# A table of counts for the heads with exact codes in the output projection: three in groups 4 to 6, and four slots for dequantised weights

**Profile.** One profiled execution on the slowest core, in us unless ns is written; L12 is line 12 of the kernel. 1 busy time (PEld: TensorE's weight loads), 2 busy tenths in 40 slices (PEclk: granted clock), 3 DMA queues, 4 the chain that ended last, 5 costly groups with the idle time before them and its releaser, 6 DMA issues.

```text
span 184.1 us, 3152 instructions; the slowest of 8 cores (179.8 to 184.1 us)
## 1 busy us (share of the span) xinstructions
PE 164.3 (89%) x928; PEld 106.5 (58%) x928; DVE 154.7 (84%) x356; ACT 112.6 (61%) x248; POOL 106.4 (58%) x103
## 2 busy tenths in 40 slices
PE   6865576789899899999989998999999999999993
PEld 6754134236546456666557655865666645888871
DVE  1887998579988999989999997998859997699961
ACT  3154356948868968889757965986766043271810
POOL 2037499838658899979959995879874000000000
PEclk9999999799999999999999999999999999999999
DMA  5899999925999989999649998997792596000001
...
DMA packets 8512, 42.96 MB, mean 233 GB/s; under 512 B 944, under 2 KB 1328, under 8 KB 4528
## 3 DMA queue, kind: packets, MB, share of 16 engines
...
## 4 chain that ended last, share of the span: by engine, by line
PE 47%; DMA 12%; DVE 8%; issue 4%; POOL 3%; ACT 0%; DVEq 0%; ACTq 0%
PE bank L1135 11%; DMA codes_in<-qkv_codes 7%; PE bank L1023 6%; PE bank L1015 6%; DMA codes_in<-o_codes 5%; PE bank L983 4%; PE bank L1108 4%; PE bank L974 4%; PE bank L992 3%; PE bank L970 3%; POOL codes L427 2%; PE bank L1035 1%; PE bank L1036 1%; DVE w_lo L508 1%; DVE part L778 1%
## 5 line engine op out<-in xcount | busy, mean ns | idle before, releaser
L974 PE MATMUL bank<-xt_hi,codes 128*128 128x512 f16 x60 | 23.3, 388 | 7.9 <-DVE acc L774 2.4
L470 POOL TENSOR_SCALAR probs<-probs,recips 128x128 f32<-128x128 f32 (+3 forms) x32 | 20.6, 649 | 12.5 <-DVE recips L795 12.2
L778 DVE SCALAR_TENSOR_TENSOR part<-bank,scales_sb,part 128x512 f32<-128x512 f32 x32 | 23.9, 746 | 3.9 <-ACT part L633 2.5
L427 POOL TENSOR_SCALAR codes<-codes_in 128x512 f16<-128x512 int32 (+1 forms) x17 | 20.7, 1220 | 9.0 <-DMA codes_in<-qkv_codes 6.6
L983 PE MATMUL bank<-roped 128*128 128x128 f32 (+3 forms) x64 | 23.4, 457 | 0.1
L974 PE MATMUL bank<-xt_lo,codes 128*128 128x512 f16 x60 | 23.2, 387 | 0.0
L662 ACT ACTIVATE swapped<-acc 64x512 f32<-64x512 f32 x32 | 20.1, 629 | 3.6 <-DVE acc L774 2.7
L640 ACT ACTIVATE probs<-probs,lowest 128x128 f32<-128x128 f32 (+3 forms) x32 | 17.9, 561 | 5.7 <-DVE lowest L788 5.4
L605 POOL TENSOR_TENSOR own<-own,scaled_o 128x512 f32<-128x512 f32 x14 | 20.0, 1426 | 1.9 <-DVE scaled_o L821 1.6
L970 PE MATMUL bank<-xt_hi,codes 128*128 128x128 f16 x128 | 17.3, 220 | 3.5 <-POOL codes L427 1.6
L774 DVE SCALAR_TENSOR_TENSOR part<-bank,scales_sb,part 128x128 f32<-128x128 f32 x64 | 18.0, 342 | 1.9 <-ACT part L630 1.0
...
## 6 DMA issues: line engine op xcount, KB each, us to landing
...
```

The lines of the kernel that those rows point to most:

```text
L427: last = ops.tensor_scalar(dst, src, -8.0, 1.0, ALU.add, ALU.mult)
L470: last = ops.tensor_scalar(p, p, by, 1.0, ALU.mult, ALU.mult)
L778: last = nc.vector.scalar_tensor_tensor(out=dst, in0=src[:], scalar=by, in1=so_far, op0=ALU.mult, op1=ALU.add)
L974: last = nc.tensor.matmul(dst[:], wk[:, kb], xx[:, kb], start=xx is xt_hi, stop=xx is xt_lo)
```

**Starting point.**

| | before |
|---|---|
| median of 3 runs (lowest to highest) | 187.09 us (186.69 to 188.51) |
| the profiled execution | 186.22 us |
| span of its slowest core | 184.1 us |
| TensorE busy | 164.3 us (89%) |
| VectorE busy | 154.7 us (84%) |
| ScalarE busy | 112.6 us (61%) |
| GpSimd busy | 106.4 us (58%) |
| mean DMA rate, bytes moved | 233 GB/s, 42.96 MB |

**Reference program.**

```python
def dequant(codes, scales):                      # groups of 128 rows
    return (codes.astype(float32) - 8.0) * repeat(scales, 128, axis=0)

# x: (2, 512, 512); 32 query heads, 8 key/value heads, head size 128
h = layernorm(x)
q, k, v = (h @ dequant(c, s) for c, s in (q_codes_scales, k_codes_scales, v_codes_scales))
q, k = rope(q), rope(k)                          # k, v repeated for 4 query heads each
attn = softmax(q @ k.T * 128 ** -0.5 + causal)
x = x + (attn @ v) @ dequant(o_codes, o_scales)  # o: 4096 x 512
n = layernorm(x); n = n * rsqrt(mean(n * n) + 1e-5) * ln_w
x = x + (silu(n @ gate_w.T) * (n @ up_w.T)) @ down_w.T   # inner size 1792
```

**Change tried.** The constant number of heads with exact codes becomes a table by group: two in groups 0 to 3, three in groups 4 to 6, none in group 7. The ring of tiles for dequantised weights shrinks from six to four. The tiles for exact codes and for the split values are sized for three heads, and the indices follow the table. The order of the steps is another one on every engine; of these the load queue's is shown, the end of GpSimd's, and the part of ScalarE's up to group 1's scores.

```diff
-EXACT = 2
-SCALED = HPG - EXACT
-WEIGHTS = 6
-EXACT_GROUPS = 7
+EXACT = (2, 2, 2, 2, 3, 3, 3, 0)
+WEIGHTS = 4
+EXACT_GROUPS = sum(n > 0 for n in EXACT)
+MOST_EXACT = max(EXACT)
...
 SP_STEPS = in_order("""
-    load_x.0@0 load_x.1@0 load_x.2@0 load_x.3@0 load_small.scales@0 load.K@0 load.Q@0 load.V@0 load.K@2 load.K@1
-    load.Q@1 load_small.rope_k@0 load_small.rope_q@0 load.K@4 load_small.own@0 load_small.mask@0 load.Q@2 load.K@3
-    load.V@1 load.Q@3 load.V@2 load.O@0 load.V@4 load.V@3 load.Q@4 load.O@1 load.Q@5 load.V@5 load.K@5 load.K@6
-    load.Q@6 load.Q@7 load.V@7 load.V@6 load.O@2 load.K@7 load.O@3 load_ffn@2 load.O@4 load_ffn@1 load.O@5 load_ffn@3
-    load.O@6 load.O@7 load_ffn@4""")
+    load_x.0@0 load_x.1@0 load_x.2@0 load_x.3@0 load_small.scales@0 load.K@0 load.Q@0 load.K@2 load.V@0 load.Q@1
+    load.K@1 load_small.rope_k@0 load_small.rope_q@0 load.Q@2 load_small.mask@0 load.V@2 load_small.own@0 load.V@1
+    load.K@3 load.Q@3 load.Q@4 load.O@0 load.V@4 load.V@3 load.K@5 load.K@4 load.Q@5 load.O@1 load.K@6 load.V@6
+    load.V@5 load.O@2 load.Q@6 load_ffn@2 load.O@3 load.Q@7 load.K@7 load.O@4 load_ffn@3 load.V@7 load.O@5 load.O@6
+    load.O@7 load_ffn@1 load_ffn@4""")
...
 POOL_STEPS = in_order("""
...
-    to_own.0@5 to_own.1@5 normed.2@7 normed.1@7 normed.3@7 to_own.0@6 to_own.1@6""")
...
+    to_own.0@5 normed.0@7 to_own.1@5 normed.2@7 normed.3@7 normed.1@7 to_own.2@5 to_own.0@6 to_own.1@6 to_own.2@6""")
 ACT_STEPS = in_order("""
...
-    scaled.V0@0 swap.Q@0 scaled.K0@1 swap.K@0 scaled.Q0@1 exp.0@0 convert.V@1 swap.K@1 scaled.V0@1 copy_v@0 exp.1@0
-    swap.Q@1 exp.2@0 scaled.K0@2 copy_pt.0@0 exp.3@0 convert.V@2 scaled.Q0@2 copy_pt.1@0 swap.K@2 copy_pt.2@0
...
+    scaled.V0@0 swap.Q@0 scaled.K0@1 swap.K@0 scaled.Q0@1 swap.K@1 exp.0@0 convert.V@1 copy_v@0 exp.1@0 scaled.V0@1
+    convert.V@2 exp.2@0 swap.Q@1 copy_pt.0@0 scaled.K0@2 copy_pt.1@0 copy_pt.2@0 scaled.Q0@2 exp.3@0 swap.K@2
...
-            o_exact = early("o_exact", [P, 2, EXACT * HID], F32R)
-            o_hi = early("o_hi", [HD, EXACT * OWN], F32R)
-            o_lo = early("o_lo", [HD, EXACT * OWN], F32R)
+            o_exact = early("o_exact", [P, 2, MOST_EXACT * HID], F32R)
+            o_hi = early("o_hi", [HD, MOST_EXACT * OWN], F32R)
+            o_lo = early("o_lo", [HD, MOST_EXACT * OWN], F32R)
...
         def by_weights(g):
-            return SCALED if g < EXACT_GROUPS else HPG
+            return HPG - EXACT[g]
...
         def exact_at(g):
-            return EXACT * min(max(g, 0), EXACT_GROUPS)
+            return sum(EXACT[:max(g, 0)])
+
+        def exact_heads(tensor, g):
+            return tensor[:, 0:EXACT[g] * OWN].rearrange("p (h t c) -> p t h c", h=EXACT[g], c=OWN_T)
...
             def add_to_own(g, n):
-                i = EXACT * g + n
+                i = exact_at(g) + n
...
             def exact_codes(g):
...
-                nc.scalar.activation(o_exact[:, g % 2], codes_in[:, g % 2, O_AT + SCALED * HID:O_AT + HPG * HID],
+                nc.scalar.activation(o_exact[:, g % 2, 0:EXACT[g] * HID],
+                                     codes_in[:, g % 2, O_AT + by_weights(g) * HID:O_AT + HPG * HID],
                                      ACT.Copy, bias=-8.0).then_inc(exact_set, 1)
...
-                    pe.wait_ge(own_added, EXACT * EXACT_GROUPS)
+                    pe.wait_ge(own_added, sum(EXACT))
```

More of the change, by code:

```diff
@@ L101 @@
-POOL_STEPS = in_order("""
[L102 to L110, removed]
-    to_own.0@5 to_own.1@5 normed.2@7 normed.1@7 normed.3@7 to_own.0@6 to_own.1@6""")
@@ L112 @@
-ACT_STEPS = in_order("""
-    root_x.0@0 root_x.1@0 root_x.2@0 x_hi.0@0 x_hi.1@0 root_x.3@0 x_hi.2@0 x_hi.3@0 scaled.K0@0 scaled.Q0@0
-    scaled.V0@0 swap.Q@0 scaled.K0@1 swap.K@0 scaled.Q0@1 exp.0@0 convert.V@1 swap.K@1 scaled.V0@1 copy_v@0 exp.1@0
-    swap.Q@1 exp.2@0 scaled.K0@2 copy_pt.0@0 exp.3@0 convert.V@2 scaled.Q0@2 copy_pt.1@0 swap.K@2 copy_pt.2@0
[L116 to L128, removed]
@@ new lines @@
+POOL_STEPS = in_order("""
+    convert.K@0 center_x.2@0 convert.Q@0 convert.V@0 convert.Q@1 convert.K@1 convert.K@2 cosine.K@0 cosine.Q@0
+    sine.K@0 rope_sum.K@0 convert.Q@2 cosine.K@1 cosine.Q@1 normed.0@0 normed.1@0 sine.K@1 normed.2@0 rope_sum.K@1
+    cosine.K@2 normed.3@0 convert.Q@3 convert.K@3 cosine.Q@2 sine.K@2 rope_sum.K@2 normed.0@1 normed.2@1 normed.1@1
+    convert.K@4 normed.3@1 convert.Q@4 cosine.Q@3 cosine.K@3 convert.K@5 sine.K@3 rope_sum.K@3 normed.0@2 normed.1@2
+    convert.K@6 normed.2@2 convert.Q@5 to_own.0@0 sine.K@4 cosine.K@4 to_own.1@0 normed.3@2 rope_sum.K@4 normed.0@3
+    to_own.0@1 cosine.Q@4 normed.1@3 cosine.K@5 normed.2@3 sine.K@5 to_own.1@1 normed.3@3 convert.Q@6 normed.0@4
+    rope_sum.K@5 cosine.Q@5 normed.1@4 normed.2@4 to_own.0@2 convert.Q@7 normed.3@4 to_own.1@2 sine.K@6 convert.K@7
+    cosine.Q@6 cosine.K@6 normed.0@5 to_own.0@3 rope_sum.K@6 to_own.1@3 normed.2@5 normed.1@5 sine.K@7 to_own.0@4
+    normed.3@5 to_own.1@4 normed.0@6 cosine.K@7 cosine.Q@7 rope_sum.K@7 normed.2@6 normed.1@6 to_own.2@4 normed.3@6
+    to_own.0@5 normed.0@7 to_own.1@5 normed.2@7 normed.3@7 normed.1@7 to_own.2@5 to_own.0@6 to_own.1@6 to_own.2@6""")
@@ new lines @@
+ACT_STEPS = in_order("""
+    root_x.0@0 root_x.1@0 root_x.2@0 x_hi.0@0 root_x.3@0 x_hi.1@0 x_hi.2@0 x_hi.3@0 scaled.K0@0 scaled.Q0@0
+    scaled.V0@0 swap.Q@0 scaled.K0@1 swap.K@0 scaled.Q0@1 swap.K@1 exp.0@0 convert.V@1 copy_v@0 exp.1@0 scaled.V0@1
+    convert.V@2 exp.2@0 swap.Q@1 copy_pt.0@0 scaled.K0@2 copy_pt.1@0 copy_pt.2@0 scaled.Q0@2 exp.3@0 swap.K@2
+    scaled.V0@2 exp.0@1 exp.1@1 swap.Q@2 copy_pt.3@0 scaled.K0@3 convert.V@3 convert.V@4 exp.2@1 exact@0 scaled.Q0@3
+    exp.3@1 copy_v@1 copy_pt.0@1 copy_o.1@0 swap.K@3 o_hi@0 scaled.V0@3 copy_pt.1@1 copy_pt.2@1 exp.0@2 exp.1@2
+    exact@1 copy_pt.3@1 scaled.K0@4 swap.Q@3 convert.V@5 copy_v@2 exp.2@2 scaled.Q0@4 copy_o.1@1 o_hi@1 copy_pt.0@2
+    swap.K@4 exact@2 copy_pt.1@2 scaled.V0@4 exp.3@2 copy_pt.2@2 exp.0@3 scaled.K0@5 swap.Q@4 convert.V@6 exp.1@3
+    copy_pt.3@2 exp.2@3 scaled.Q0@5 copy_v@3 copy_o.1@2 copy_pt.0@3 swap.K@5 exp.3@3 o_hi@2 exp.0@4 copy_pt.1@3
+    copy_pt.2@3 scaled.V0@5 exact@3 swap.Q@5 scaled.K0@6 copy_pt.3@3 exp.1@4 exp.2@4 copy_v@4 copy_pt.0@4 scaled.Q0@6
+    exp.3@4 o_hi@3 copy_pt.1@4 copy_pt.2@4 copy_o.1@3 swap.K@6 scaled.V0@6 exp.0@5 copy_pt.3@4 exact@4 swap.Q@6
+    scaled.K0@7 exp.1@5 exp.2@5 copy_v@5 o_hi@4 copy_pt.0@5 copy_o.1@4 scaled.Q0@7 swap.K@7 exp.3@5 exact@5
+    convert.V@7 copy_pt.1@5 copy_pt.2@5 exp.0@6 copy_pt.3@5 exp.1@6 scaled.V0@7 swap.Q@7 exp.2@6 o_hi@5 copy_o.1@5
+    exp.3@6 copy_v@6 copy_pt.0@6 exact@6 copy_pt.1@6 exp.0@7 exp.1@7 copy_pt.2@6 copy_pt.3@6 exp.2@7 exp.3@7 o_hi@6
+    copy_o.1@6 copy_v@7 copy_pt.0@7 copy_pt.1@7 copy_pt.2@7 copy_pt.3@7 table.Sqrt@0 copy_o.0@7 copy_o.1@7 z.hi@0
+    split_hi.4@0 y.root@0 table.Silu@0 silu.0@0 h_hi.0@0 silu.1@0 split_hi.6@0 split_hi.7@0 silu.2@0 h_hi.1@0 y.keep@0
+    split_hi.10@0 split_hi.11@0 h_hi.2@0 silu.3@0 h_hi.3@0""")
@@ L129 @@
 DVE_STEPS = in_order("""
-    look.0@0 moment.0@0 variance.0@0 look.1@0 inverse.0@0 moment.1@0 variance.1@0 look.2@0 inverse.1@0 center_x.0@0
-    center_x.1@0 moment.2@0 look.3@0 variance.2@0 moment.3@0 inverse.2@0 scale_up.q@0 variance.3@0 x_lo.0@0
-    inverse.3@0 center_x.3@0 scale_up.kv@0 x_lo.1@0 x_lo.2@0 x_lo.3@0 summed.K1@0 summed.K2@0 summed.K3@0 summed.Q1@0
+    look.0@0 moment.0@0 look.1@0 variance.0@0 moment.1@0 inverse.0@0 variance.1@0 center_x.0@0 look.2@0 inverse.1@0
+    moment.2@0 center_x.1@0 variance.2@0 look.3@0 moment.3@0 inverse.2@0 variance.3@0 x_lo.0@0 inverse.3@0
@@ L133 @@
+    scale_up.q@0 center_x.3@0 scale_up.kv@0 x_lo.1@0 x_lo.2@0 x_lo.3@0 summed.K1@0 summed.K2@0 summed.K3@0 summed.Q1@0
     summed.Q2@0 summed.V1@0 summed.Q3@0 summed.V2@0 summed.V3@0 sine.Q@0 summed.K1@1 summed.K2@1 summed.K3@1
-    rope_sum.Q@0 summed.Q1@1 masked.0@0 summed.Q2@1 recip.0@0 summed.Q3@1 masked.1@0 masked.2@0 summed.V1@1 recip.1@0
-    summed.V2@1 summed.V3@1 masked.3@0 summed.K1@2 recip.2@0 summed.K2@2 sine.Q@1 summed.K3@2 recip.3@0 rope_sum.Q@1
-    summed.Q1@2 summed.Q2@2 summed.Q3@2 masked.0@1 weigh.0@0 summed.V1@2 masked.1@1 summed.V2@2 sine.Q@2 recip.0@1
@@ L137 @@
[L137 to L155, removed]
+    rope_sum.Q@0 summed.Q1@1 masked.0@0 summed.Q2@1 masked.1@0 summed.Q3@1 masked.2@0 recip.0@0 recip.1@0 summed.V1@1
@@ new lines @@
+    summed.V2@1 recip.2@0 summed.V3@1 sine.Q@1 summed.K1@2 summed.K2@2 rope_sum.Q@1 summed.K3@2 masked.3@0 summed.Q1@2
+    recip.3@0 summed.Q2@2 summed.Q3@2 masked.0@1 masked.1@1 summed.V1@2 summed.V2@2 recip.0@1 summed.V3@2 sine.Q@2
+    masked.2@1 summed.K1@3 summed.K2@3 recip.1@1 summed.K3@3 weigh.0@0 rope_sum.Q@2 recip.2@1 masked.3@1 summed.Q1@3
+    weigh.1@0 recip.3@1 summed.Q2@3 masked.0@2 summed.Q3@3 o_lo@0 masked.1@2 summed.V1@3 summed.V2@3 scale_exact.0@0
+    summed.V3@3 recip.0@2 recip.1@2 scale_exact.1@0 summed.K1@4 masked.2@2 summed.K2@4 weigh.0@1 sine.Q@3 summed.K3@4
@@ new lines @@
```

(76 more changed lines are left out.)

**After the run.** Slower: a run takes 1.9% more time than it did.

| | before | after |
|---|---|---|
| median of 5 runs (lowest to highest) | 186.96 us (186.69 to 188.51) | 192.74 us (190.47 to 193.63) |
| ratio, 95% interval | | 1.0188 (1.0125 to 1.025) |
| the profiled execution | 186.22 us | 191.19 us |
| span of its slowest core; mean of the eight | 184.1; 181.5 us | 189.0; 187.7 us |
| start of the second norm, mean of the eight cores | 142.8 us | 148.8 us |

The kernel is slower by 1.9%. In some executions, profiled ones of experiments among them, the granted clock of some cores stood at 0.81 from about 154 us on, inside the feed-forward part, so the ratio leaves those out and the experiments are compared at the start of the second norm, which lies ahead of that. All of the loss is ahead of it too: 6.0 us, against 0.2 us behind it.

A forecast was written before the change was run, and what follows sets the result against it. From 115 us to the second norm the prediction took TensorE, almost solid in the chain of waits, as the bound. Heads -1.2, additions +0.8 and loads -1.1 summed to -1.5 us: 185.6 us, range 182.8 to 189.3 us.

The forecast's parts named there:

- The loads of the new order give 1.1 us back: Load queue: converting V of groups 1 and 2 earlier and loading Q of group 4 sooner returns an estimated 1.1 us.
- The load of 13.7 us in the chain: Chain of waits: a load of codes taking 13.7 us, ahead of which the new order was to put Q of group 4.
- A TensorE microsecond taken out of groups 4 to 6 is worth a microsecond, so the heads save 1.2 us: TensorE from 115 us to the second norm: three heads change from 0.86 to 0.46 us each, 1.2 us less.
- GpSimd's additions cost 0.8 us in front of own: Four additions (5.7 us) behind the last softmax scaling hold up the matmul that adds own; 0.8 us charged.
- The strongest way to the other side: GpSimd's 4.3 us delay softmax scalings and turns of groups 5 to 7: about 189.5 us; slower by over 1% given 0.24.
- Four slots for dequantised weights suffice: Ring of dequantised weights: four slots should be enough, with one such head for each of groups 4 to 6.

**Why the prediction was wrong.**

The forecast was 185.6 us, 0.8% faster; measured was a ratio of 1.0188, slower. **The main cause is the new order of the steps on the engines, not the three heads.** The new order with two heads in place of three began the second norm at 148.7 us, the changed kernel at 148.8, the kernel before at 142.8. One dequantisation stood late in that run; in a cleaner pair, both in a mixed order (that of the kernel before up to 100 us, then the new one), three heads gave 146.2 and two 146.0 us. The heads alone, in the old order, cost 6.0 us too, so the two losses don't add: the new order makes room for the heads and costs as much itself. Most of that arises early: at the first K projection of group 4 the changed kernel is 3.7 us late (64.5 for 60.8 us). With the old order put back up to 100 us it caught up to there, then lost 1.1 us where the two orders were joined, and kept 2.6 us at the second norm. So some 3.7 us belong to the first 100 us and the other 2.3 to the new order behind them.

**The loads of the new order give 1.1 us back: failed, with the wrong sign.** The forecast looked at one long wait of the load queue, 15.2 us for a conversion on ScalarE, and took its removal for a gain. The wait did go (2.5 us in all of 17.8), but the queue stood longer for VectorE's scalings (58.1 for 20.3 us) and GpSimd's conversions (40.7 for 27.9 us), each time on the slowest core. The load of 13.7 us in the chain was Q of group 5, and Q of group 4 stood ahead of it in the old list as well. The new list puts the load of V of group 0 behind one that waits for the first conversion, and K of group 1 behind a load four times as large: V of group 0 landed at 17.1 for 13.7 us, K of group 1 at 22.6 for 16.3 us. Moreover GpSimd's new list has two steps out of turn. It begins with the first conversion, and the normalisation of the third token tile stands behind it for no reason of its own: 11.2 for 9.5 us, the first projections at 13.6 for 11.9 us. And it converts Q of group 1 ahead of K of group 1, so that K waits for Q's load, however early its own codes land. With the normalisation alone put back, the second norm came 1.0 us earlier, since K of group 1 was still projected late (23.8 for 22.4 us in the kernel before); with the first loads of V of group 0 and K of group 1 put back as well, 2.1 us earlier. That is the largest single piece found. The codes of K of group 1 then landed at 16.3 us again, and it was still projected 0.9 us later than in the kernel before, behind the conversion of Q; no run put that step back by itself.

**A TensorE microsecond taken out of groups 4 to 6 is worth a microsecond, so the heads save 1.2 us: failed.** The product is shorter, 0.46 for 0.86 us, as forecast. But exact heads don't follow each other at 0.46 us. Product, VectorE's scaling and the next product take turns on one PSUM bank, at about 1.5 us a head at the end of group 6, and the next group's values wait for the last scaling. So three heads saved nothing against two in the mixed order (146.2 and 146.0 us). In the changed kernel the last values begin 0.14 us after the third scaling ends (142.02 after 141.88 us, means of the cores), and the same distance, 0.14 to 0.15 us, showed in six more kernels with a third head. The new order puts five products whose results nothing uses into that stretch; where they were taken out, the second norm stayed at 146.2 us, and the wait they had filled came out as 0.44 us of idle TensorE or more. The row of a product gives its price in a stream, not that of the turn it has to wait for.

**GpSimd's additions cost 0.8 us in front of own: failed in this order.** GpSimd's last addition ended at 143.75 us, and the product that needs all of them (own) began at 144.29 us, directly behind the values. The new order does make room for them. In the old one they cost dearly: three heads in the lists of the kernel before gave 6.0 us, nearly all in the last 30, with VectorE's scalings waiting 4.4 us for additions on one core. The strongest way to the other side that the forecast named, 189.5 us by way of GpSimd, is thus the fate of the heads without the new order; the changed kernel was slow in another way.

**Four slots for dequantised weights suffice: held as far as it was seen.** The wait for a free slot ends no wait of note in the traces (0.02 us in the changed kernel, mean of the cores).

What stays open is the rest of the last 40 us. With two heads and the new order from 100 us on, the second norm was 3.2 us later than before; 1.1 us of that arose where the two orders were joined, and the other 2 us were not traced to one step. Some 0.7 us of them are idle TensorE (1.0 for 0.3 us up to the last values, mean of the cores), more than half of it a longer wait for the low part of group 5's values (o_lo); in the changed kernel that wait is 0.7 us. No run put it back. The load of group 5's output codes also landed later, at 115.3 for 109.9 us, but in the changed kernel no conversion or dequantisation was seen to wait for it.
